# A selective-scan stage whose Silu is computed from the hyperbolic tangent, split over three engines

## The chip, the cores and the metric

One core of one Trainium2 chip runs the whole program. Its five engines work side by side and meet only at semaphores: TensorE (PE in the profile, with PEld for its weight loads), VectorE (DVE), ScalarE (ACT), GpSimd (POOL) and the queue engine SyncE (SP). The metric is the device time of one execution in microseconds, lower is better. Times of the kernel before agree within 0.05% from run to run.

## What is computed

The program is one layer stack on an input of 4 sequences of 1024 tokens with 128 features: a state-space block (the scan), a mixture of experts, an attention block, and the mixture once more. The change lies in the first block:

```python
xBC = jax.nn.silu(_causal_depthwise_conv(xBC, conv_w, conv_b))   # 512 channels, 4 taps
x, Bm, Cm = xBC[..., :256], xBC[..., 256:384], xBC[..., 384:]
h = h * exp(dt * A) + (dt * x) outer Bm                          # token by token, 4 heads
y = (h contracted with Cm) + D * x
y = y * silu(z);  y = y * rsqrt(mean(y * y) + eps) * norm_w;  out = y @ W_out.T
```

Silu is v * sigmoid(v). It equals (v/2) * (1 + tanh(v/2)), which is the form that the changed kernel uses.

## The kernel before

`mamba_scan` (from L237) does the scan in 8 chunks of 128 tokens. A chunk has 4 units, one for each sequence b = 0 to 3, so that there are 32 units, and a step of every engine handles one unit. In a step an engine does pieces that belong to different units: what is still to come, what is current, and what is finishing. The text calls a step by its b, and each engine's queue is fixed by the order in its `step` function. Inside the loop nothing is scheduled at run time: an engine that meets an unfulfilled wait holds up all that stands behind it in its queue.

The causal convolution runs ahead of the rest. Its items are the 4 slices m = 0 to 3 of 128 channels of a chunk, each 128 channels by 4 sequences by 128 tokens (128x512). TensorE projects an item (`in_proj`, L399) seven units ahead. ScalarE copies it from PSUM (`pre_copy`, L494) and makes the first tap (L496). VectorE adds three taps (`tap`, L598), the last of them into `acc`. Then ScalarE applies Silu, `silu` at L504, from `acc` into one of two buffers `xs`.

TensorE's step (L458) is `front` of the next unit (transposes of `xs`, L410, and the product at L411), `in_proj`, `back` of the unit before (L431, L432, L435), `decays` of the next unit (L419, L420) and `outputs` (L449, L454). `front` of unit b = 0 of the next chunk, in step b = 3, waits for all four slices of `xs`. `back` waits for the scores of VectorE, for `xscaled` of GpSimd and for VectorE's `y2`.

ScalarE's step (L545) is `tokens_first` (L511), `pre_copy`, `decays` (Exp, L517), `out_transpose` (L522), `squares` (L531) and `out_proj` (L543). At the end of step b = 1 it does the four Silus of the next chunk. Silu and Exp each need a table load on ScalarE when the other was used last.

VectorE's step (L638) is a tap, the masked scores (L608), a tap, `from_state` (L617), the last tap, `output` (L636) and `next_state` (L627). GpSimd's step (L723) is `gated` for the unit two before (y3 at L704, y4 at L708) and then `scaled` (L720), which makes the three scaled forms of x that `back` reads in TensorE's next step.

SyncE loads parts of the running sums for `decays`, nine small loads for a chunk (`load_t`, `load_i`). For the first chunk GpSimd issues four of them (L751 to L753).

The order around the change, in the code before:

```python
def silu(n, s):
    if known(n, 2, CHUNKS):
        act.wait_ge(state_psum, (n - 1) * NB)
    for m in range(CONV_CHUNKS):
        act.wait_ge(conv_tap, (n * CONV_CHUNKS + m + 1) * HIST)
        nc.scalar.activation(xs[s][:, m, :, :], acc[:, m, :, :], ACT.Silu).then_inc(xs_ready, 1)
...
    if b == 1 and known(n, 0, CHUNKS - 1):       # last in ScalarE's step
        silu(n + 1, 1 - s)
...
for stage, d in ((gated, -GATED), (scaled, 0)):  # GpSimd's step
```

Of the kernel before, what the change touches and what calls it, by code (L numbers as in the profile page):

```python
# [17 lines left out]
P = 128  # L18
# [218 lines left out]
def mamba_scan(nc, sh, args):  # L237
    X, hT, zs = sh.X, sh.hT, sh.zs
    with ExitStack() as ctx:
# [39 lines left out]
        far_ready = sem("far_ready")  # L279
# [3 lines left out]
        hist_clear = sem("hist_clear")  # L283
        first_tap = sem("first_tap")
        xs_ready = sem("xs_ready")
        seg_signs = sem("seg_signs")
# [4 lines left out]
        seg_first = sem("seg_first")  # L291
# [80 lines left out]
        FIRST_IN = (LOADS_T // 2 + 1) * 16  # L372

        @block.sync
        def _(sp):
            sp.dma_start(seg_t[:].rearrange("r s b h t -> r (s b) (h t)"),
                         args["seg_signs"].unsqueeze(1).broadcast_to([SEG_ROWS, 2 * NB, SSM_HEADS * P])).then_inc(seg_signs, 16)
            sp.wait_ge(seg_step, 7)
            sp.dma_start(sh.cum_dram, parts[:].rearrange("p q x t -> p (q x t)")).then_inc(parts_out, 16)
            sp.wait_ge(seg_signs, 16)  # L380
            sp.wait_ge(far_ready, 3)
            sp.wait_ge(parts_out, 16)
            for n in range(CHUNKS):
                if n >= 2:
                    sp.wait_ge(decay_psum, (n - 1) * NB)
                for h in range(SSM_HEADS if n else SSM_HEADS // 2):
                    for q in range(2):
                        load_t(sp, n, h, q, seg_in)
                load_i(sp, n, seg_in)
                sp.wait_ge(seg_in, FIRST_IN + n * CHUNK_LOADS * 16)  # L390

        @block.tensor
        def _(pe):
# [20 lines left out]
            def decays(unit):  # L414
                n, b, s = unit
                if b == 0:
                    pe.wait_ge(seg_in, n * (CHUNK_LOADS * 16) + FIRST_IN)
# [58 lines left out]
            pe.wait_ge(far_ready, 2)  # L476
            pe.wait_ge(cum_exp, 3)
            pe.wait_ge(seg_first, LOADS_T // 2 * 16)
# [7 lines left out]
        def _(act):  # L486
            def pre_copy(item):
# [3 lines left out]
                if odd:  # L491
                    act.wait_ge(hist_clear, 1)
# [6 lines left out]
            def silu(n, s):  # L499
                if known(n, 2, CHUNKS):  # L500
                    act.wait_ge(state_psum, (n - 1) * NB)
                for m in range(CONV_CHUNKS):
                    act.wait_ge(conv_tap, (n * CONV_CHUNKS + m + 1) * HIST)
                    nc.scalar.activation(xs[s][:, m, :, :], acc[:, m, :, :], ACT.Silu).then_inc(xs_ready, 1)  # L504
# [40 lines left out]
            def step(unit):  # L545
                n, b, s = unit
                for stage, d in ((tokens_first, FRONT_AHEAD), (pre_copy, ITEMS_AHEAD), (decays, DECAY_AHEAD),
# [3 lines left out]
                if b == 1 and known(n, 0, CHUNKS - 1):  # L551
                    silu(n + 1, 1 - s)

            dtx = sh.dtx[:].rearrange("p t h -> p (t h)")
            pre_copy((0, 0, 0))
# [5 lines left out]
            pre_copy((0, 1, 0))  # L561
            act.wait_ge(sp_dve, 2)
# [19 lines left out]
        def _(dve):  # L582
            def tap(k):
                def stage(item):
# [10 lines left out]
                    if k == HIST:  # L595
                        dve.wait_ge(xs_ready, less(j, CONV_CHUNKS - 1))
# [41 lines left out]
            def step(unit):  # L638
                item = ITEMS_AHEAD - 1

# [12 lines left out]
            dve.wait_ge(hist_clear, 1)  # L653
# [25 lines left out]
            taps(3)  # L679
            for m in range(2):  # L680
                nc.vector.tensor_scalar(Wn[:, m, :], sh.W_outT[:, m, :], sh.norm_w[:, m:m + 1], None,
                                        ALU.mult).then_inc(wn_ready, 1)
            taps(4)
            dve.wait_ge(cum_exp, 3)
# [12 lines left out]
        def _(pool):  # L697
# [25 lines left out]
            def step(unit):  # L723
                for stage, d in ((gated, -GATED), (scaled, 0)):
# [24 lines left out]
            pool.wait_ge(seg_signs, 16)  # L749
            pool.wait_ge(parts_out, 16)  # L750
# [1035 lines left out]
def attn_groups(nc, sh, args):  # L1786


    with ExitStack() as ctx:
# [21 lines left out]
        split_turn = sem("split_turn")  # L1811
# [6 lines left out]
        mask_turn = sem("mask_turn")  # L1818
# [118 lines left out]
        def _(pool):  # L1937
# [9 lines left out]
            def split(g):  # L1947
# [5 lines left out]
                nc.gpsimd.sem_inc(split_turn, 1)  # L1953
# [4 lines left out]
                nc.gpsimd.sem_inc(split_turn, 1)  # L1958
# [4 lines left out]
            def mask(g, u):  # L1963
                kind = UNITS[u][0]
                pool.wait_ge(s_taken, score_event(g, LAST_BANK[u]) + 1)
                nc.gpsimd.sem_inc(mask_turn, 1)
# [473 lines left out]
```

## Time and profile before

| | |
|---|---|
| time, median of 3 runs | 1331.07 us (1330.6 to 1331.22) |
| time of the profiled execution | 1329.93 us |
| its span | 1328.1 us, so 1.8 us lie around the span |
| TensorE busy | 1113.3 us (84%) |
| VectorE busy | 972.0 us (73%) |
| ScalarE busy | 862.0 us (65%) |
| GpSimd busy | 542.1 us (41%) |
| the scan in the span | about 37 to 219 us |
| in it (182 us), busy | TensorE 158.8, VectorE 138.2, ScalarE 147.0, GpSimd 101.3 us |

A timeline line has start, duration, engine, source line, operation, output and inputs, and in brackets the idle time of the engine just before it with what ended that. A line that ends in x4 merges four instructions in a row. Two instructions of one engine overlap a little, so that the next one starts somewhat before the end of the last. Shares over the whole span say little on the scan, which takes 14% of it.

### The profile page before, as it was taken

Reading aid. Unit: us, or ns where it says so; the run is one execution under the profiler, and the core shown is the slowest. Engines: PE = TensorE matmul, PEld = TensorE weight load, DVE = VectorE, ACT = ScalarE, POOL = GpSimd, SP = SyncE. Lnnn points to the kernel's source line nnn. Section 1 sums busy time; section 2 is a strip of 40 time slices with the busy share of each in tenths; the row PEclk is TensorE's granted clock in tenths of the full one; section 3 lists DMA queues with packets and bytes.
Section 4 is the critical chain, followed back from the end, with each engine's and each line's share of the span. In section 5 each row is a group of like instructions: output and inputs, shape, how many; then the busy total and the mean of one; then the engine's idle time right before and its main releaser. Section 6 shows DMA issues by size and latency. Waiting matters only on the chain. (4 is left out here: it accounts for less than half of the span.)

```text
span 1328.1 us, 34211 instructions
## 1 busy us (share of the span) xinstructions
PE 1113.3 (84%) x9718; PEld 780.7 (59%) x9719; DVE 972.0 (73%) x2252; ACT 862.0 (65%) x2057; POOL 542.1 (41%) x628
## 2 busy tenths in 40 slices
PE   5699995869999974557998998989999878999991
PEld 4367674659999972322333333333333748999991
DVE  5688875876666656669997997979980795666666
ACT  4788885436666644432886887878887735666660
POOL 0356662056777761121221222221322046777771
PEclk9799996679999996665998999989999798999995
DMA  4000001601111114841112111211200341111117
GB/s 120 22 5 2 3 3 40 252 21 46 51 50 51 50 55 137 252 157 26 28 39 42 28 28 39 40 28 29 51 4 26 127 153 39 51 51 51 49 52 197
DMA packets 83431, 82.91 MB, mean 62 GB/s; under 512 B 17802, under 2 KB 68118, under 8 KB 83322
## 3 DMA queue, kind: packets, MB, share of 16 engines
q1 hardware_dynamic: 68730, 57.90, 15.5%
q0 software_dynamic: 10368, 21.53, 5.6%
q10 hardware_dynamic: 4224, 2.10, 0.5%
q8 instruction: 60, 0.98, 0.3%
q14 instruction: 49, 0.40, 0.1%
HBM read 51.99 MB, written 29.43 MB: 61 GB/s over the span
## 5 line engine op out<-in xcount | busy, mean ns | idle before, releaser
L2201 DVE TENSOR_REDUCE ag_cand<-ag_pM 128x8 f32<-128x1024 f32 (+2 forms) x288 | 339.1, 1220 | 33.9 <-PE ag_pM L2020 20.3
L2157 ACT ACTIVATE ag_Pt<-ag_pS 128x512 f32<-128x512 f32 x576 | 309.3, 601 | 83.6 <-PE ag_pS L2046 77.7
L2046 PE MATMUL ag_pS<-a_q,a_k 51*128 51x512 bf16 (+3 forms) x768 | 188.5, 337 | 11.8 <-issue 10.7
L2020 PE MATMUL ag_pM<-a_k,a_q 48*128 48x128 bf16 (+3 forms) x1152 | 174.1, 291 | 16.0 <-DVE ag_cand L2201 10.5
L2086 PE MATMUL ag_pO<-ag_Pt,a_vg 128*32 128x256 f32 (+2 forms) x2304 | 180.3, 396 | 0.4 <-POOL ag_Pt L1975 0.4
L784 POOL DMA_INDIRECT f_xg<-h_rows,f_source x152 | 149.3, 982 | 62.4 <-issue 36.6
L1975 POOL TENSOR_SCALAR_AFFINE_SELECT ag_Pt<-ag_Pt 128x512 f32<-128x512 f32 (+1 forms) x96 | 75.7, 789 | 230.2 <-ACT ag_Pt L2157 229.0
L2046 PEld LDWEIGHTS ag_pS<-a_q,a_k 51*128 51x128 bf16 x768 | 56.7, 95 | 140.3 <-ACT ag_Pt L2157 113.1
L1478 DVE SCALAR_TENSOR_TENSOR f2e_act_r<-f2e_pA,f2e_w,f2e_gl 128x128 f32<-128x128 f32 x228 | 66.0, 345 | 33.1 <-ACT f2e_gl L1432 31.6
L1478 DVE SCALAR_TENSOR_TENSOR f1e_act_r<-f1e_pA,f1e_w,f1e_gl 128x128 f32<-128x128 f32 x228 | 66.0, 345 | 31.1 <-ACT f1e_gl L1432 31.1
L1344 POOL DMA_INDIRECT results<-f2e_yb,f_row x76 | 75.6, 995 | 31.7 <-issue 21.7
L2020 PEld LDWEIGHTS ag_pM<-a_k,a_q 48*128 48x128 bf16 x1152 | 65.3, 98 | 39.2 <-DVE ag_cand L2201 29.3
L1344 POOL DMA_INDIRECT results<-f1e_yb,f_row x76 | 75.5, 994 | 31.3 <-issue 22.2
L2086 PEld LDWEIGHTS ag_pO<-ag_Pt,a_vg 128*32 128x32 f32 x2304 | 48.6, 109 | 66.1 <-issue 42.0
L1393 PE MATMUL f1e_pY<-f_We,f1e_act_r 128*128 x456 | 65.2, 279 | 4.3 <-DVE f1e_yb L1487 2.8
L1393 PE MATMUL f2e_pY<-f_We,f2e_act_r 128*128 x456 | 65.2, 279 | 4.0 <-issue 2.1
L1432 ACT ACTIVATE f2e_gl<-f2e_pG,f2e_w 128x128 f32<-128x128 f32 x228 | 66.7, 362 | 1.7 <-PE f2e_pG L1366 1.5
L1432 ACT ACTIVATE f1e_gl<-f1e_pG,f1e_w 128x128 f32<-128x128 f32 x228 | 66.7, 362 | 1.6 <-PE f1e_pG L1366 1.5
L1366 PE MATMUL f2e_pG<-f2e_xT,f2e_w 128*128 128x128 f32 x456 | 64.8, 279 | 0.0
L1458 DVE COPY f1e_w<-f_W 128x518 f32 x76 | 37.3, 490 | 37.1 <-PE f1e_pA L1366 19.1
L1366 PE MATMUL f2e_pA<-f2e_xT,f2e_w 128*128 128x128 f32 x456 | 64.4, 278 | 0.0
L1366 PE MATMUL f1e_pG<-f1e_xT,f1e_w 128*128 128x128 f32 x456 | 64.0, 277 | 0.0
(360 smaller groups left out, 2489.2 us busy)
## 6 DMA issues: line engine op xcount, KB each, us to landing
f_W<-in_We SPq DMA_DIRECT2D x8, 1152.0 KB, 11.1
qk_parts<-a_part SPq DMA_DIRECT2D x16, 384.0 KB, 3.1
a_q<-qk_parts SPq DMA_DIRECT2D x28, 192.0 KB, 3.8
a_k<-qk_parts SPq DMA_DIRECT2D x28, 192.0 KB, 4.3
f_We<-in_We SPq DMA_DIRECT2D x8, 576.0 KB, 12.3
all_big<-results SPq DMA_DIRECT2D x16, 256.0 KB, 3.3
qk_parts<-a_part SPq DMA_DIRECT2D x16, 256.0 KB, 3.6
f2e_back<-results SPq DMA_DIRECT2D x16, 256.0 KB, 5.5
```

What stands on the lines that cost most here:

```text
L784: nc.gpsimd.indirect_dma_start(sh.xg[j % UNROLL][:], None, sh.h_dram, bass.IndirectOffsetOnAxis(ap=sh.source[:, j:j + 1], axis=0)).then_in ...
L1344: nc.gpsimd.indirect_dma_start(sh.results, bass.IndirectOffsetOnAxis(ap=sh.row[:, j:j + 1], axis=0), yb[j % 2][:], None).then_inc(y_out[j ...
L1366: t = nc.tensor.matmul(p[:, k, :], w1[u][:, m * P:(m + 1) * P], xT[s][:], start=True, stop=True)
L1393: t = nc.tensor.matmul(pY[:, 0:D], act_r[s][:, k, :], sh.We2[:, ds(e, 1), k, :].rearrange("p a d -> p (a d)"), start=(k == 0), stop=(k == ...
L1432: t = nc.scalar.activation(gl[s][:, k, :], pG[s][:, k, :], ACT.Gelu, bias=w[:, BE1 + k:BE1 + k + 1])
L1478: t = nc.vector.scalar_tensor_tensor(act_r[s][:, k, :], pA[s][:, k, :], w[:, BE1 + KR + k:BE1 + KR + k + 1], gl[s][:, k, :], ALU.add, ALU. ...
L1975: nc.gpsimd.affine_select(diag, diag, pattern, ALU.is_ge, zero, base=0, channel_multiplier=-1).then_inc(masked, 1)
L2020: t = nc.tensor.matmul(pM[p][:, r, at * P:(at + count) * P], q[s][rows, j, qt * P:(qt + 1) * P], k[s][rows, j, first * P:(first + count) * ...
L2046: return nc.tensor.matmul(out[:, at * P:at * P + n], k[s][lanes, j, kt * P:(kt + 1) * P], q[s][lanes, j, tiles.start * P:tiles.stop * P], ...
L2086: t = nc.tensor.matmul(pO[32 * h:32 * h + 32, cols[0] * P:cols[1] * P], vg[s][:, key, h, :], src[:, at * P:at * P + n], start=first, stop= ...
L2157: nc.scalar.activation(Pt[u % UNIT_SLOTS][:, r, :], pS[slot][:], ACT.Exp, scale=SCALE).then_inc(s_taken, 1)
L2201: nc.vector.tensor_reduce(out, src, AX, ALU.max).then_inc(m_taken, 1)
```

## The change

The convolution's weights and bias are halved once by GpSimd, so that `acc` holds v/2. ScalarE takes the tangent of `acc`. For slices 1 and 3 VectorE then forms (tanh + 1) * acc in one instruction. For slices 0 and 2 ScalarE adds the one (Identity with a bias) after its own tangent has ended, and GpSimd multiplies by `acc`. The four slices no longer come together at the end of step b = 1: slices 1 and 0 stand at the very beginning of step b = 1, slices 3 and 2 at the beginning of step b = 2, on all three engines. Ahead of the loop the first chunk's slices are put between other work. All nine loads of the first chunk now come from SyncE, and GpSimd issues none. A few semaphores are merged; those of the attention block that are renamed are only counted up and nobody waits for them.

```diff
+        def times_half(eng, engine, n, s, m):
+            x = xs[s][:, m, :, :]
+            eng.wait_ge(tanh_ready, tangents(n, m))
+            if m % 2:
+                engine.scalar_tensor_tensor(x, x, 1.0, acc[:, m, :, :], ALU.add, ALU.mult).then_inc(xs_odd, 1)
+            else:
+                engine.tensor_tensor(x, x, acc[:, m, :, :], ALU.mult).then_inc(xs_even, 1)
+        SILU_AT = {1: (1, 0), 2: (3, 2)}
...
# SyncE
-                for h in range(SSM_HEADS if n else SSM_HEADS // 2):
+                for h in range(SSM_HEADS):
...
# TensorE, front
-                    pe.wait_ge(xs_ready, (n + 1) * CONV_CHUNKS)
+                    pe.wait_ge(xs_even, (n + 1) * 2)
+                    pe.wait_ge(xs_odd, (n + 1) * 2)
...
# ScalarE
+            def tangent(n, s, m):
+                if m == 1 and known(n, 2, CHUNKS):
+                    act.wait_ge(state_psum, (n - 1) * NB)
+                act.wait_ge(conv_tap, (n * CONV_CHUNKS + m + 1) * HIST)
+                x = xs[s][:, m, :, :]
+                nc.scalar.activation(x, acc[:, m, :, :], ACT.Tanh).then_inc(tanh_ready, 1)
+                if m % 2 == 0:
+                    act.wait_ge(tanh_ready, tangents(n, m) - 1)
+                    nc.scalar.activation(x, x, ACT.Identity, bias=sh.ones[:, 0:1]).then_inc(tanh_ready, 1)
...
             def step(unit):
                 n, b, s = unit
+                for m in SILU_AT.get(b, ()) if known(n, 0, CHUNKS - 1) else ():
+                    tangent(n + 1, 1 - s, m)
...
-                if b == 1 and known(n, 0, CHUNKS - 1):
-                    silu(n + 1, 1 - s)
...
             pre_copy((0, 1, 0))
+            tangent(0, 0, 0)
...
-            silu(0, 0)
+            tangent(0, 0, 1)
+            tangent(0, 0, 2)
             pre_copy((1, 0, 1))
+            tangent(0, 0, 3)
...
# VectorE, first in its step (and for the first chunk after taps(3) and taps(4))
+                for m in SILU_AT.get(b, ()) if known(n, 0, CHUNKS - 1) else ():
+                    if m % 2:
+                        times_half(dve, nc.vector, n + 1, 1 - s, m)
...
# GpSimd, first in its step
+                for m in SILU_AT.get(b, ()) if known(n, 0, CHUNKS - 1) else ():
+                    if m % 2 == 0:
+                        times_half(pool, nc.gpsimd, n + 1, 1 - s, m)
...
+            nc.gpsimd.tensor_scalar(sh.conv_w[:], sh.conv_w[:], 0.5, None, ALU.mult).then_inc(cleared, 1)
+            nc.gpsimd.tensor_scalar(sh.conv_b[:], sh.conv_b[:], 0.5, None, ALU.mult).then_inc(cleared, 1)
...
+            times_half(pool, nc.gpsimd, 0, 0, 0)
...
-            for h in range(SSM_HEADS // 2, SSM_HEADS):
-                for q in range(2):
-                    load_t(pool, 0, h, q, seg_first)
+            times_half(pool, nc.gpsimd, 0, 0, 2)
```

## Rows read from the trace of the kernel before

**Rows 1.** Groups by line, scan only: count, busy us and mean ns.
```profile
L504 ACT ACT_TABLE_LOAD x8 | 10.3, 1283 | 0.1
```

**Rows 2.** Timeline of TensorE: the same instruction in four steps in a row.
```profile
109.77 0.39 PE L419 MATMUL m_pD<-m_seg_t,m_seg_i 48*128 48x512 bf16 x1
...
114.83 0.37 PE L419 MATMUL m_pD<-m_seg_t,m_seg_i 48*128 48x512 bf16 x1 [0.25 <-DMA m_seg_i<-cum_parts]
...
120.18 0.39 PE L419 MATMUL m_pD<-m_seg_t,m_seg_i 48*128 48x512 bf16 x1
...
124.65 0.39 PE L419 MATMUL m_pD<-m_seg_t,m_seg_i 48*128 48x512 bf16 x1
```

**Rows 3.** Timeline of ScalarE: end of a step, next step's start, the Silus.
```profile
108.95 2.19 ACT L504 ACTIVATE m_xs<-m_acc 128x512 f32<-128x512 f32 x4
...
121.59 0.37 ACT L522 COPY m_yT<-m_pO 128x256 f32<-128x256 f32 x1
...
122.41 0.49 ACT L511 COPY m_xB<-m_pT 128x384 f32<-128x384 f32 x1
```

**Rows 4.** Timeline of VectorE: one operation in two steps, b = 3 and b = 0.
```profile
114.89 0.69 DVE L608 TENSOR_TENSOR m_M<-m_decay,m_pT 128x512 f32<-128x512 f32 x1 [1.24 <-ACT m_decay L517]
...
118.90 0.68 DVE L608 TENSOR_TENSOR m_M<-m_decay,m_pT 128x512 f32<-128x512 f32 x1
```

**Rows 5.** Timeline of TensorE: start of a step b = 1, and its back.
```profile
121.28 0.36 PEld L410 LDWEIGHTS m_pT<-all_ident,m_xs 128*128 128x128 f32 x3
...
122.80 1.00 PE L431 MATMUL m_pY<-m_xf,m_M 128*128 128x64 f32 x8
```

**Rows 6.** Timeline of GpSimd: scaled in the same step b = 1.
```profile
123.41 1.47 POOL L720 TENSOR_TENSOR m_xf<-m_xB,m_coef 128x768 f32<-128x768 f32 x1
```

**Rows 7.** Timeline at the end of the scan, where TensorE waits for GpSimd.
```profile
204.50 0.72 POOL L708 TENSOR_TENSOR m_y<-m_y,m_zs 128x256 f32<-128x256 f32 x1 [0.78 <-ACT m_sq L531]
205.19 1.47 POOL L720 TENSOR_TENSOR m_xf<-m_xB,m_coef 128x768 f32<-128x768 f32 x1
206.62 0.72 POOL L704 TENSOR_TENSOR m_y<-m_y,m_xf 128x256 f32<-128x256 f32 x1
206.75 1.08 PE L431 MATMUL m_pY<-m_xf,m_M 128*128 128x64 f32 x8 [0.82 <-POOL m_xf L720]
207.41 0.72 POOL L708 TENSOR_TENSOR m_y<-m_y,m_zs 128x256 f32<-128x256 f32 x1
```

**Rows 8.** Groups by line and shape: the nearest operations to the new ones.
```profile
L1986 POOL TENSOR_TENSOR all_X<-all_X,all_bo 128x512 f32<-128x512 f32 x8 | 9.8, 1256 | 0.0
L1754 ACT ACTIVATE a_part<-aq_pQ,all_bqk 128x512 bf16<-128x512 f32 x16 | 11.0, 687 | 25.2 <-PE aq_pQ L1768 25.2
L598 DVE SCALAR_TENSOR_TENSOR m_acc<-m_pre,m_conv_w,m_pX 128x512 f32<-128x512 f32 x32 | 23.6, 739 | 0.2
```

**Rows 9.** A later stage: one VectorE line (min/median/max ns), and GpSimd beside it.
```profile
L1219 DVE TENSOR_TENSOR all_big<-f1r_place_nos,f1r_slot_at x4: 1211/1841/3235, 266.1 to 280.3; 128x2048 bf16<-128x2048 bf16 x4
...
270.71 6.49 POOL L913 TENSOR_TENSOR f1r_token_at<-f1r_at_tile,all_choice_no 128x1216 bf16<-128x1216 bf16 x2 [1.36 <-DVE f1r_at_tile L1216]
...
271.89 3.23 DVE L1219 TENSOR_TENSOR all_big<-f1r_place_nos,f1r_slot_at 128x2048 bf16<-128x2048 bf16 x1
```

**Rows 10.** Timeline of TensorE: end of the first chunk, and around the last Silus.
```profile
81.48 0.39 PE L419 MATMUL m_pD<-m_seg_t,m_seg_i 48*128 48x512 bf16 x1
...
179.22 0.36 PEld L410 LDWEIGHTS m_pT<-all_ident,m_xs 128*128 128x128 f32 x3
...
183.84 1.08 PE L431 MATMUL m_pY<-m_xf,m_M 128*128 128x64 f32 x8
...
194.90 0.39 PE L419 MATMUL m_pD<-m_seg_t,m_seg_i 48*128 48x512 bf16 x1
```

**Rows 11.** Timeline: TensorE's last projection ahead of the loop; SyncE's loads for a chunk.
```profile
57.78 0.50 PEld L399 LDWEIGHTS m_pX<-m_hT,m_W_inT 128*128 128x128 f32 x2 [5.51 <-DVE m_acc L598]
...
110.56 2.48 SPq L362 DMA_DIRECT2D m_seg_t<-cum_parts  x8
```

More of the change, by code:

```diff
@@ L282, in mamba_scan @@
         conv_tap = sem("conv_tap")
-        hist_clear = sem("hist_clear")
+        cleared = sem("cleared")
         first_tap = sem("first_tap")
-        xs_ready = sem("xs_ready")
-        seg_signs = sem("seg_signs")
+        tanh_ready = sem("tanh_ready")
+        xs_even = sem("xs_even")
+        xs_odd = sem("xs_odd")
         seg_step = sem("seg_step")
@@ L371, in mamba_scan, with tangents @@
         CHUNK_LOADS = LOADS_T + 1
-        FIRST_IN = (LOADS_T // 2 + 1) * 16
+        def tangents(n, m):
+            first = isinstance(n, int) and n == 0
+            return n * (CONV_CHUNKS + 2) + ({0: 2, 1: 3, 2: 5, 3: 6} if first else {1: 1, 0: 3, 3: 4, 2: 6})[m]
+        def times_half(eng, engine, n, s, m):
[6 more added lines that the diff above has]
+        SILU_AT = {1: (1, 0), 2: (3, 2)}
         @block.sync
@@ L376, in _ @@
             sp.dma_start(seg_t[:].rearrange("r s b h t -> r (s b) (h t)"),
-                         args["seg_signs"].unsqueeze(1).broadcast_to([SEG_ROWS, 2 * NB, SSM_HEADS * P])).then_inc(seg_signs, 16)
+                         args["seg_signs"].unsqueeze(1).broadcast_to([SEG_ROWS, 2 * NB, SSM_HEADS * P])).then_inc(parts_out, 16)
+            sp.wait_ge(parts_out, 16)
             sp.wait_ge(seg_step, 7)
             sp.dma_start(sh.cum_dram, parts[:].rearrange("p q x t -> p (q x t)")).then_inc(parts_out, 16)
-            sp.wait_ge(seg_signs, 16)
-            sp.wait_ge(far_ready, 3)
-            sp.wait_ge(parts_out, 16)
+            sp.wait_ge(cleared, 6)
+            sp.wait_ge(parts_out, 32)
             for n in range(CHUNKS):
@@ L389, in _ @@
                 load_i(sp, n, seg_in)
-                sp.wait_ge(seg_in, FIRST_IN + n * CHUNK_LOADS * 16)
+                sp.wait_ge(seg_in, (n + 1) * CHUNK_LOADS * 16)
         @block.tensor
@@ L595, in stage @@
                     if k == HIST:
-                        dve.wait_ge(xs_ready, less(j, CONV_CHUNKS - 1))
+                        if known(item[0], 1, CHUNKS):
+                            dve.wait_ge(xs_odd if m % 2 else xs_even, item[0] * 2 + (m // 2 - 1))
                         out = acc[:, m, :, :]
@@ L639, in step @@
                 item = ITEMS_AHEAD - 1
+                n, b, s = unit
+                for m in SILU_AT.get(b, ()) if known(n, 0, CHUNKS - 1) else ():
+                    if m % 2:
+                        times_half(dve, nc.vector, n + 1, 1 - s, m)
                 for stage, d in ((tap(1), item), (scores, 0), (tap(2), item), (from_state, -BACK), (tap(3), item),
@@ L679, in _ @@
             taps(3)
+            times_half(dve, nc.vector, 0, 0, 1)
             for m in range(2):
@@ L683, in _ @@
             taps(4)
+            times_half(dve, nc.vector, 0, 0, 3)
             dve.wait_ge(cum_exp, 3)
@@ L723, in step @@
             def step(unit):
+                n, b, s = unit
+                for m in SILU_AT.get(b, ()) if known(n, 0, CHUNKS - 1) else ():
+                    if m % 2 == 0:
+                        times_half(pool, nc.gpsimd, n + 1, 1 - s, m)
                 for stage, d in ((gated, -GATED), (scaled, 0)):
@@ L1810, in attn_groups @@
         m_joined = sem("m_joined")
-        split_turn = sem("split_turn")
+        pool_turn = sem("pool_turn")
         split_step = sem("split_step")
@@ L1965, in mask @@
                 pool.wait_ge(s_taken, score_event(g, LAST_BANK[u]) + 1)
-                nc.gpsimd.sem_inc(mask_turn, 1)
+                nc.gpsimd.sem_inc(pool_turn, 1)
                 if kind == "middle":
```

31 lines of the change are left out of this document (10 added, 21 removed).

## The prediction

> **What bounds the kernel now.** I read the page's slices first, to find the scan, then the groups by line in it, then the timeline of each engine over one chunk, and last the waits. ScalarE loads the Silu table eight times at 1.28 us [rows 1], and the Exp table once after each of the seven Silu groups of the loop. That looks like 19 us to be had. But the timeline of TensorE says how much of it counts. One instruction, repeated in each step, comes 4.47 us after the last where nothing is late, and 5.06 and 5.35 us after it in the two steps that follow the Silus [rows 2]. The 4.47 us are TensorE's own length of a step: in it matmul follows matmul. (The row names a DMA as what ended a wait; that load had been issued a chunk earlier, and what came last was ScalarE's Exp, late behind the second table load.) So a chunk loses 0.59 + 0.88 = 1.47 us to the Silus, and no more. ScalarE's lump of load, four Silus (2.19 us [rows 3]) and load takes 4.75 us, of which ScalarE's idle time in the other steps hides the rest. The loss comes by way of VectorE, which waits 1.24 us for the Exp [rows 4] and then needs its own pace, 4.01 us from step to step [rows 4] against TensorE's 4.47, to catch up.
>
> The sum is made against the profiled execution (1329.93 us, 1.8 us of it outside the span). The median of the runs lies 1.14 us above it, and I add the difference to the median. A measurement of this kernel can tell about 0.2% (2.7 us) from no change.
>
> **The change, part by part.** ScalarE: a chunk loses 2 x 1.28 + 2.19 = 4.75 us and gets four tangents and two Identities. A tangent I price as a Silu, 0.61 us, with 0.52 us from start to start (four take 2.19 [rows 3]). An Identity of 128x512 with a bias took 0.69 [rows 8]; a plain function of that size takes 0.61, so the bounds are close and I take 0.69. No row shows a tangent, so none shows whether it needs a load beside Exp. The scan's loop runs Copy, Identity, Square and Exp without any load between them, so I take none; the other case is a rival.
>
> The Trainium skill, page "ScalarE: Activation LUTs", section "Table sets: the hidden batching unit", lists tanh in the table set of exp. By that rule the loads go, as taken here; no row of this case can show it yet.
>
> VectorE: two products a chunk, 0.74 us each [rows 8], 0.66 net of overlap. GpSimd: two products of 128x512, priced by an addition of that size, 1.256 us [rows 8]; the bounds are its 256-element product, 0.72, and its 768-element one, 1.47 [rows 7].
>
> Now the place, which decides. I count from U, the start of TensorE's step b = 1 (121.28 [rows 5]). ScalarE ends the step before with three instructions that start at U + 0.31, as TensorE's output is ready only then, and comes to the new step at U + 1.13 (121.59 and 122.41 [rows 3]). There the tangents of slices 1 and 0 now start, at 1.13 and 1.65. The second ends at 2.26, the Identity that waits for it runs from 2.30 to 3.00. GpSimd's product starts at 3.09, with a wake-up of 0.09 (205.19 + 1.47 to 206.75 [rows 7]). **Behind that wait stand y3, y4 and scaled in GpSimd's queue.** The product takes 1.25, y3 to y4 0.79, y4 to scaled 0.69, scaled 1.47 [rows 7]: scaled ends at 3.09 + 1.25 + 0.79 + 0.69 + 1.47 = 7.29. Before, it ended at 3.60 (123.41 + 1.47 [rows 6]). TensorE's back of this unit stands in the next step, 1.52 us after that step's start [rows 5], so at U + 4.475 + 1.52 = 6.00. With the wake-up it can start at 7.38: **TensorE waits 1.38 us**. The 2.3 us of room that GpSimd had are gone.
>
> Step b = 2, counted from its own start V. ScalarE's lump in b = 1 is 1.8 us long, but ScalarE had idled ahead of the Exp, so it comes to step b = 2 at V + 1.44. Tangents at 1.44 and 1.96, Identity to 3.31, product from 3.40 on GpSimd (free since 7.29 - 4.475 = 2.82), then y3 at 4.65, y4 at 5.44, scaled 6.13 to 7.60, TensorE from 7.69. It is due at V + 4.475 + 1.38 + 1.52 = 7.38 and waits 0.31 us. Its front, which needs all of xs, starts at V + 5.86 and finds slice 2 done at 4.66.
>
> VectorE in b = 1: its first tap started at about U + 0.96 (118.90 + 4.01 [rows 4] is its next L608, and a tap of 0.66 stands ahead of that); now the product waits for the tangent until 1.83 and the tap starts at 2.5. The third tap ends at 5.5, so that in_proj would be 0.5 us late; that lies inside the 1.38. Tangent 3 needs that same tap and finds it done 0.35 us earlier. In b = 2 VectorE's product waits 0.1 us at most, and by step b = 0 its taps are in time again, as TensorE's late steps give it 1.7 us. So the late Exp and the lag of VectorE, which cost 1.47, are gone, and 1.38 + 0.31 = 1.69 comes from GpSimd: **+0.22 us a chunk**, in five chunks +1.1.
>
> A rule on the ports: rows show VectorE's product of two SBUF operands at 1.21 us alone, and at 3.23 us when GpSimd was in a product of its own [rows 9]. The new VectorE product has two SBUF operands, the taps have one. In b = 2 it falls on scaled (V + 1.35 to 2.82) and would start 0.7 us later. VectorE has that room, so it stays out of the sum.
>
> The Trainium skill, page "SBUF — State Buffer", section "SBUF: two separate sides", calls the port that the two share an exclusive lock, where the second to come blocks until the first is done. By that rule GpSimd would also wait for VectorE, which is the third rival below; the trace agrees with it for VectorE, whose 3.23 us are a wait and then 1.21.
>
> The first chunk has shorter steps, as TensorE does no outputs yet, so the same lateness is less hidden: by the same steps I get the end of it (81.48 [rows 10]) 0.9 us later. The last group has no in_proj in the steps behind it, so back of step b = 2, at 183.84, stands only 4.62 after the start of step b = 1 at 179.22 [rows 10], not 6.00; the chain holds it until 7.3 after that start, +2.7. Part of this replaces what the Silus cost there, and 194.90 [rows 10] becomes about 196.5: +1.6.
>
> Ahead of the loop: the tangent of slice 0 and its Identity stand before the Ln, whose result VectorE then gets when it gets there anyway; cover gone, 1.4 us would count. One table load of four goes. TensorE's last projection, which waits for VectorE [rows 11], can start 0.3 us sooner, as ScalarE copies its input sooner. SyncE issues nine loads instead of five at 0.31 us each (2.48 / 8 [rows 11]) while that projection is still awaited or runs, so moving GpSimd's four costs nothing; without that cover it would be 4 x 0.31 = 1.2 us. GpSimd's halving of the weights and its first two products fall where it waited. Sum ahead of the loop: -0.3. The renamed semaphores: nothing.
>
> **Sum:** -0.3 + 0.9 + 1.1 + 1.6 = +3.3 us, so 1331.07 + 3.3 = 1334.4 us. With GpSimd's product at its ends (0.72 or 1.47) each of the seven groups moves by -0.53 or +0.21: -0.4 to +4.8, so 1330.7 to 1335.9 us.
>
> **The rivals.**
>
> Faster: GpSimd's chain is not what TensorE waits for. It decides if scaled of step b = 1 ends before U + 5.9, so if the chain is 1.4 us shorter than I add it up. For it: GpSimd is the least busy engine. Against: it is one queue, and each link has a row. Then only VectorE's 0.5 us is left of the 1.47, a gain of 0.97 in six groups and 0.3 ahead of the loop: -6, so 1325 us. Chance 0.18.
>
> Slower: VectorE does not catch up. In a chunk it has 4 x 0.47 = 1.9 us of room and gets 1.3 of products, 1.0 of waits and, by the rows on the port, 0.7. If the last tap of step b = 3 then ends over 0.8 us later than I have it, the 0.88 us of the step after stays as it is today: +0.88 in six groups, +5.3 on the forecast, so 1339.7 us. Chance 0.17.
>
> GpSimd waits for the port too: in b = 2 VectorE's product, started at V + 2.82 behind scaled, would hold GpSimd's until 3.56 instead of 3.40. GpSimd's two products beside VectorE's took 6.49 us together [rows 9]; whether a wait is in that, the row can't say. 0.16 in seven groups is +1.1, so 1335.5 us. Chance 0.08.
>
> The tangent needs its own table: the change doesn't remove the loads but doubles them. Each group starts 1.28 later, which goes to back one to one: at least 7 x 1.28 = 9 more, 1343 us or above. Chance 0.05.
>
> **How the numbers follow.** The forecast has 0.52. Its own range, 1330.7 to 1335.9, lies on both sides of 1333.7, the bound of slower by 0.2%: I give 0.28 to slower, 0.22 to the same and 0.02 to faster. With the rivals in their order: slower 0.28 + 0.16 + 0.06 + 0.05 = 0.55, same 0.22 + 0.01 + 0.02 = 0.25, faster 0.18 + 0.02 = 0.20. The range takes in the forecast's bounds and most of the slower rival, and goes below to the start of the faster one: 1328.0 to 1339.5 us.
>
> **What would show it.** Right: no table load between the first Exp and the last one in the loop; L419's distances 4.47, then about 5.85 and 4.8, then 4.47; TensorE's wait ahead of back in step b = 2 ends with GpSimd's scaled; GpSimd idles some 3 us ahead of its first product. Wrong: distances of 4.47 in b = 2; a wait for VectorE's taps in b = 0; loads at the tangents.

## The result, and the profile after

The changed kernel takes 1336.53 us (median of 6 runs, 1334.36 to 1344.14) against 1330.87 us (6 runs, 1328.93 to 1332.0): a ratio of 1.0052, 95% interval 1.0036 to 1.0068, so 4.8 to 9.0 us slower. Its profiled execution took 1334.36 us, 4.4 more than that of before.

The groups by line of the scan show that the intended saving is there: count, busy us, mean ns, and idle time ahead with what ended it.

```profile
L384 POOL TENSOR_TENSOR m_xs<-m_xs,m_acc 128x512 f32<-128x512 f32 x16 | 20.7, 1293 | 36.7 <-ACT m_xs L520 36.6
L533 ACT ACTIVATE m_decay<-m_pD 128x512 f32<-128x512 f32 x32 | 19.0, 595 | 26.5 <-PE m_pD L435 26.5
L517 ACT ACTIVATE m_xs<-m_acc 128x512 f32<-128x512 f32 x32 | 18.7, 636 | 0.8 <-DVE m_acc L619 0.8
L382 DVE SCALAR_TENSOR_TENSOR m_xs<-m_xs,m_acc 128x512 f32<-128x512 f32 x16 | 15.3, 957 | 8.3 <-ACT m_xs L517 8.1
...
L520 ACT ACTIVATE m_xs<-m_xs,all_ones 128x512 f32<-128x512 f32 x16 | 11.6, 722 | 0.5
...
L517 ACT ACT_TABLE_LOAD x1 | 1.3, 1283 | 0.0
```

The eight loads of [rows 1] are one, and none stands between the first Exp and the last one of the loop. But GpSimd (L384) idled 36.7 us ahead of its sixteen products, and nearly all of that ended with ScalarE's Identity (L520).

The timeline of one chunk shows what that does. First TensorE, then ScalarE, GpSimd and VectorE of the same step b = 1 and the next one; the last row is from the last group.

```profile
121.59 0.39 PE L434 MATMUL m_pD<-m_seg_t,m_seg_i 48*128 48x512 bf16 x1
126.06 0.39 PE L434 MATMUL m_pD<-m_seg_t,m_seg_i 48*128 48x512 bf16 x1
130.22 1.08 PE L446 MATMUL m_pY<-m_xf,m_M 128*128 128x64 f32 x8 [0.95 <-issue]
132.15 0.39 PE L434 MATMUL m_pD<-m_seg_t,m_seg_i 48*128 48x512 bf16 x1
...
136.99 0.39 PE L434 MATMUL m_pD<-m_seg_t,m_seg_i 48*128 48x512 bf16 x1
...
141.46 0.39 PE L434 MATMUL m_pD<-m_seg_t,m_seg_i 48*128 48x512 bf16 x1
...
123.82 1.16 ACT L517 ACTIVATE m_xs<-m_acc 128x512 f32<-128x512 f32 x2
125.02 0.72 ACT L520 ACTIVATE m_xs<-m_xs,all_ones 128x512 f32<-128x512 f32 x1
...
125.81 1.28 POOL L384 TENSOR_TENSOR m_xs<-m_xs,m_acc 128x512 f32<-128x512 f32 x1 [4.08 <-ACT m_xs L520]
127.04 0.74 POOL L731 TENSOR_TENSOR m_y<-m_y,m_xf 128x256 f32<-128x256 f32 x1
127.96 0.73 POOL L735 TENSOR_TENSOR m_y<-m_y,m_zs 128x256 f32<-128x256 f32 x1 [0.18 <-POOL m_y L731]
128.66 1.46 POOL L747 TENSOR_TENSOR m_xf<-m_xB,m_coef 128x768 f32<-128x768 f32 x1
...
124.50 0.69 DVE L382 SCALAR_TENSOR_TENSOR m_xs<-m_xs,m_acc 128x512 f32<-128x512 f32 x1 [0.85 <-ACT m_xs L517]
...
129.34 1.33 DVE L382 SCALAR_TENSOR_TENSOR m_xs<-m_xs,m_acc 128x512 f32<-128x512 f32 x1 [0.15 <-ACT m_xs L517]
...
189.57 1.08 PE L446 MATMUL m_pY<-m_xf,m_M 128*128 128x64 f32 x8 [2.78 <-POOL m_xf L747]
```

L434 is the L419 of [rows 2]. Its distances are 4.47, 6.09, 4.84 and 4.47 us, where they were 4.47, 5.06, 5.35 and 4.47: the step behind the table loads is better by half a microsecond, the one ahead of it worse by one. The GpSimd rows are the chain that the prediction wrote down: scaled ends at 128.66 + 1.46 = 130.12, where in [rows 6] it ended 3.60 us after the start of the step, and TensorE's back (L446) starts at 130.22. The row calls the end of its wait "issue", but it starts 0.10 us behind scaled, and in the last group, where the wait is 2.78 us, the releaser is named: scaled, L747.

For the comparisons below the start of this TensorE instruction cuts the scan into parts. Each column is worked out from one profiled execution; "first" is the first five steps, "a chunk" the mean of the next five groups of four, "last" the last six steps. The last two columns are the timed runs; each ratio is to the kernel before, run beside that kernel (medians 1330.87 us for after, 1330.95 for E0 to E3, 1331.17 for E4 to E7, 1331.88 for E8 to E10; E0 is the kernel after again).

| kernel | loop starts at | first | a chunk | last | last start | median, us | ratio to before (95%) |
|---|---|---|---|---|---|---|---|
| before | 59.78 | 21.70 | 19.33 | 24.02 | 202.14 | | |
| after | 59.60 | 22.31 | 19.83 | 25.91 | 206.95 | 1336.53 | 1.0036 to 1.0068 |
| after, again | 59.23 | 22.08 | 19.83 | 25.90 | 206.34 | 1337.16 | 1.0026 to 1.0059 |
| E1 tangent only | 59.87 | 19.53 | 17.89 | 21.73 | 190.60 | 1318.62 | 0.9870 to 0.9917 |
| E2 GpSimd doesn't wait | 58.91 | 22.86 | 18.72 | 23.52 | 198.90 | 1330.72 | 0.9976 to 1.0009 |
| E3 GpSimd's product last | 59.53 | 22.37 | 19.64 | 25.09 | 205.19 | 1334.00 | 1.0010 to 1.0041 |
| E4 last, and mid-step | 59.05 | 23.36 | 18.43 | 23.56 | 198.11 | 1325.95 | 0.9941 to 0.9974 |
| E5 last, VectorE first | 58.83 | 22.25 | 20.09 | 28.17 | 209.68 | 1336.68 | 1.0035 to 1.0064 |
| E6 mid-step only | 58.49 | 21.94 | 20.41 | 27.04 | 209.50 | 1339.88 | 1.0036 to 1.0078 |
| E7 all on VectorE | 58.76 | 23.21 | 19.67 | 24.86 | 205.19 | 1333.93 | 1.0007 to 1.0036 |
| E8 third tangent early | 58.88 | 20.70 | 18.44 | 23.68 | 195.44 | 1325.51 | 0.9941 to 0.9969 |
| E9 both behind taps | 58.73 | 21.22 | 19.03 | 27.05 | 202.16 | 1331.80 | 0.9980 to 1.0014 |
| E10 half a product | 58.35 | 22.53 | 19.28 | 27.59 | 204.88 | 1332.25 | 0.9982 to 1.0018 |

The scan of the changed kernel is later by -0.18 + 0.61 + 5 x 0.50 + 1.89 = 4.8 us. TensorE's granted clock is not the reason: from 64 us to the last start it is 1.00 in both kernels. In some of the other runs it was not. It fell to 0.50, the lower of its two levels (1.2 instead of 2.4 GHz), in the last group of E3, E5, E6, E9 and E10 and in two chunks of E6, and it stood there longer than elsewhere in the first part of E2, E4, E7 and E10. So the columns "first" and "last" hold the clock as well as the order of the work; the chunks hold the order alone, except in E6.

### The profile page after: what moved, and what is told of

Read it like the earlier page. It is cut to its first block and busy times, and to the rows that moved or that the text cites. A ratio compares the mean times of both kernels' runs of the same rounds, so it can differ in the third digit from the quotient of the medians.

```text
span 1332.5 us, 34270 instructions
## 1 busy us (share of the span) xinstructions
PE 1111.8 (83%) x9718; PEld 779.8 (59%) x9719; DVE 985.0 (74%) x2268; ACT 854.7 (64%) x2058; POOL 560.3 (42%) x642
## 5 line engine op out<-in xcount | busy, mean ns | idle before, releaser
L1396 PE MATMUL f1e_pA<-f1e_xT,f1e_w 128*128 128x128 f32 x456 | 64.6, 279 | 0.0
```

The costliest lines, as they stand in the source:

```text
L1396: t = nc.tensor.matmul(p[:, k, :], w1[u][:, m * P:(m + 1) * P], xT[s][:], start=True, stop=True)
```

## The experiments

The theory was: GpSimd's queue behind its wait for ScalarE's Identity is what TensorE waits for. The main rival was VectorE, whose queue waits too. Three runs took the change apart, and the kernel after ran once more beside them.

**The kernel after again.**

> The kernel after unchanged, for its scatter beside the others on one chip: 1334 to 1337 with the mean granted clock at 0.903 to 0.904; where a run is over 1339, theory says its mean granted clock is at 0.900 or less and its steps between decays in the scan are the same.

1337.16 us (12 runs, 1333.19 to 1340.27). The profiled execution happened to be the longest, 1340.27 us at a mean granted clock of 0.899; its chunks are the same 19.83 us. The median is just above the 1334 to 1337 expected; the two runs above 1339 have mean granted clocks of 0.897 and 0.899, as expected. The windows show where part of the 6 us came from. Each row has a stretch, its length, the busy time of TensorE, its weight loads, VectorE, ScalarE and GpSimd, then the granted clock of TensorE, the share of time in which the DMA engines were busy, and their GB/s. They are the attention and the first part of the second mixture, of the profiled execution of after and then of this one.

```profile
631.90:1029.30 397.40, 363.52 (x4441) 148.63 (x4440) 324.03 (x335) 317.33 (x612) 92.21 (x169) 0.97 0.15 30
1029.30:1084.70 55.40, 47.19 (x281) 37.29 (x282) 41.10 (x139) 31.26 (x62) 5.64 (x3) 0.85 0.52 182
```

```profile
632.70:1032.40 399.70, 365.68 (x4440) 149.41 (x4440) 324.11 (x335) 317.32 (x612) 92.13 (x169) 0.97 0.14 30
1032.40:1089.00 56.60, 49.03 (x282) 39.57 (x283) 41.49 (x139) 31.36 (x62) 5.75 (x3) 0.82 0.51 178
```

2.3 and 1.2 us of the difference lie here, long after the scan, the second at a granted clock of 0.82 against 0.85. Another 1.4 us lie between the scan and the first of these stretches and 1.7 behind the second. So single times of this program scatter by several us for reasons outside the change, and the parts of the scan are the sharper measure. The kernel before scatters too: 29 runs beside these took 1325.38 to 1336.02 us, so that the 0.05% of its first three runs was too narrow a measure. What sets the clock in these stretches stays open.

**E1: only the table loads away.**

```diff
-    nc.scalar.activation(xs[s][:, m, :, :], acc[:, m, :, :], ACT.Silu).then_inc(xs_ready, 1)
+    nc.scalar.activation(xs[s][:, m, :, :], acc[:, m, :, :], ACT.Tanh).then_inc(xs_ready, 1)
```

> The kernel before with Tanh in place of Silu in the scan and nothing else (left out: the multiplication of the tangent by the sums and the added one, so the gate's product takes the bare tangent). It removes the table loads and adds no instruction. If a load is worth what TensorE's decays show (1.47 us in each of five chunks, about as much in the first chunk, 1.4 to 2.3 in the last group, some 0.3 ahead of the loop), about 11 us below the kernel before: 1320, between 1317 and 1322. If every removed load counts with its own length, 19 us: 1312. If the loads lay beside other work, no change.

1318.62 us, 12.3 below the kernel before, and the scan ends 11.5 us earlier. TensorE's timeline has one distance left:

```profile
101.77 0.39 PE L419 MATMUL m_pD<-m_seg_t,m_seg_i 48*128 48x512 bf16 x1
106.24 0.39 PE L419 MATMUL m_pD<-m_seg_t,m_seg_i 48*128 48x512 bf16 x1
110.72 0.39 PE L419 MATMUL m_pD<-m_seg_t,m_seg_i 48*128 48x512 bf16 x1
115.19 0.39 PE L419 MATMUL m_pD<-m_seg_t,m_seg_i 48*128 48x512 bf16 x1
```

A chunk is 17.89 us, 4 x 4.47. So the loads cost 1.4 us a chunk of TensorE's time, as its distances said, and 11.5 us over the whole scan, not the 19 us that ScalarE spent on them. In the chunks TensorE is now at its own pace, so no arrangement of the change could make them shorter.

**E2: GpSimd's products without the wait.** They multiply `acc` by itself into a spare tile; size and place in the queue stay. TensorE's front now waits for the Identities in place of these products, and VectorE's last tap waits for them too.

```diff
+            if m % 2 == 0:
+                eng.wait_ge(conv_tap, (n * CONV_CHUNKS + m + 1) * HIST)
+                engine.tensor_tensor(spare[:, m // 2, :, :], acc[:, m, :, :], acc[:, m, :, :], ALU.mult).then_inc(xs_even, 1)
+                return
...
```

> The kernel after, with GpSimd's two products of a chunk on data that are ready from the start (acc times acc into a spare tile of the same size), so that its queue doesn't wait for ScalarE's Identity (left out: the multiplication by the tangent in the even slices). Theory (GpSimd's queue behind that wait makes the scaled states of the second step late): the step of 6.08 us between decays goes to about 4.9, the chunk from 19.85 to about 18.4, the kernel to 1325 to 1328. Rival (VectorE behind its longer step is what TensorE waits for): the steps stay at 19.8 and the time within 2 us of the kernel after.

The timeline: TensorE's same instruction, its late projection, and a VectorE and a GpSimd product that met.

```profile
105.22 0.39 PE L439 MATMUL m_pD<-m_seg_t,m_seg_i 48*128 48x512 bf16 x1
110.26 0.39 PE L439 MATMUL m_pD<-m_seg_t,m_seg_i 48*128 48x512 bf16 x1
114.89 0.39 PE L439 MATMUL m_pD<-m_seg_t,m_seg_i 48*128 48x512 bf16 x1
119.36 0.39 PE L439 MATMUL m_pD<-m_seg_t,m_seg_i 48*128 48x512 bf16 x1
...
126.06 1.13 PE L418 MATMUL m_pX<-m_hT,m_W_inT 128*128 x2 [0.30 <-DVE m_acc L626]
...
122.27 0.83 DVE L387 SCALAR_TENSOR_TENSOR m_xs<-m_xs,m_acc 128x512 f32<-128x512 f32 x1 [0.85 <-ACT m_xs L522]
...
122.51 1.93 POOL L754 TENSOR_TENSOR m_xf<-m_xB,m_coef 128x768 f32<-128x768 f32 x1
```

The step of 6.09 us is 5.04, and what ends TensorE's wait in it is now VectorE's last tap. A chunk goes from 19.83 to 18.72: GpSimd's wait is worth 1.1 us a chunk, and VectorE's lateness, hidden inside it, 18.72 - 17.89 = 0.8. (The product of `acc` with itself also took less, 1.04 us for 1.28. That decides nothing: scaled ends at 124.44, and TensorE's back starts at 127.02.) The theory holds for the chunk; the expected 18.4 was too good by part of VectorE's share. The time missed: 1330.72 us, as the kernel before, though the scan of the profiled execution ends 3.2 us earlier; the interval reaches down to -3.2. The products also show something new: VectorE's began first, and GpSimd's scaled then took 1.93 us in place of 1.47.

**E3: GpSimd's product last in its step.**

```diff
-                for m in SILU_AT.get(b, ()) if known(n, 0, CHUNKS - 1) else ():
-                    if m % 2 == 0:
-                        times_half(pool, nc.gpsimd, n + 1, 1 - s, m)
                 for stage, d in ((gated, -GATED), (scaled, 0)):
...
+                for m in SILU_AT.get(b, ()) if known(n, 0, CHUNKS - 1) else ():
+                    if m % 2 == 0:
+                        times_half(pool, nc.gpsimd, n + 1, 1 - s, m)
```

> The kernel after, with GpSimd's product placed last in its step, behind the product with z and the scaled states, nothing else moved. Theory: the scaled states are no longer late, but the even slice of the second step is finished some 0.9 us after front wants it, in the fourth step; a chunk of about 19.3, as before the change, and a time of 1329 to 1333. Rival (VectorE is what TensorE waits for): the time within 2 us of the kernel after.

1334.0 us, 3 below the kernel after, 1.0 above what was expected. A chunk is 19.64, not 19.3. The wait for scaled is gone, and front waits 0.96 us for the product of slice 2, as expected. What the expectation left out is VectorE: as in E2, its last tap is late for the projection, and the step ahead of front's is 5.14 us long instead of 4.47. In GpSimd's queue ahead of that product, y4 (L735) took 0.98 us instead of 0.73 beside VectorE's product.

```profile
128.15 1.13 PE L413 MATMUL m_pX<-m_hT,m_W_inT 128*128 x2 [0.40 <-DVE m_acc L619]
...
133.30 0.52 PE L425 MATMUL m_pT<-all_ident,m_xs 128*128 128x128 f32 x3 [0.96 <-POOL m_xs L384]
...
129.12 0.69 DVE L382 SCALAR_TENSOR_TENSOR m_xs<-m_xs,m_acc 128x512 f32<-128x512 f32 x1
...
129.42 0.98 POOL L735 TENSOR_TENSOR m_y<-m_y,m_zs 128x256 f32<-128x256 f32 x1 [0.18 <-POOL m_y L731]
```

**E10: half of GpSimd's product.** If the chain through GpSimd is added up rightly, a shorter link must come back one to one.

```diff
-                engine.tensor_tensor(x, x, acc[:, m, :, :], ALU.mult).then_inc(xs_even, 1)
+                engine.tensor_tensor(x[:, 0:NB // 2, :], x[:, 0:NB // 2, :], acc[:, m, 0:NB // 2, :], ALU.mult).then_inc(xs_even, 1)
```

> The kernel after with GpSimd's products on half of the slice (256 of 512 elements; left out: the multiplication of the other half of the even slices). Theory (GpSimd's queue sets the two late steps): the product takes 0.72 instead of 1.28, the step of 6.08 us goes to about 5.5, that of 4.84 to 4.5 to 4.8, a chunk of 19.0 to 19.3, and the time 3 to 5 us below the kernel after, 1331.5 to 1333.5. Rival (something else ends last): steps and time within 1 us of the kernel after.

In the chunks it does. The product takes 0.73 instead of 1.28 us, the step 5.53 instead of 6.08, a chunk 19.28 instead of 19.83, the kernel 1332.25 us. The step behind stays at 4.85, where 4.5 to 4.8 was expected: its scaled comes 0.55 us sooner too, but so does the start from which that step counts.

```profile
123.69 0.73 POOL L384 TENSOR_TENSOR m_xs<-m_xs,m_acc 128x256 f32<-128x256 f32 x1 [4.07 <-ACT m_xs L520]
...
127.55 1.08 PE L446 MATMUL m_pY<-m_xf,m_M 128*128 128x64 f32 x8 [0.40 <-issue]
```

The last group went the other way, from 25.91 to 27.59 us. TensorE's wait for scaled is shorter there as well, 2.24 us where the kernel after waits 2.78. But behind it the granted clock fell, and the same matmuls took 1.76 us instead of 1.08 (timeline, and one row of the windows):

```profile
185.26 1.76 PE L446 MATMUL m_pY<-m_xf,m_M 128*128 128x64 f32 x8 [2.24 <-POOL m_xf L747]
```

```profile
188.80:194.00 5.20, 5.20 (x26) 4.21 (x25) 1.95 (x7) 2.12 (x7) 3.14 (x4) 0.66 0.00 0
```

**E6: VectorE's products in mid-step, GpSimd left as in the change.**

```diff
-                for m in SILU_AT.get(b, ()) if known(n, 0, CHUNKS - 1) else ():
-                    if m % 2:
-                        times_half(dve, nc.vector, n + 1, 1 - s, m)
...
+                    if i == 3 and known(n, 0, CHUNKS - 1):    # ahead of from_state
+                        for m in SILU_AT.get(b, ()):
+                            if m % 2:
+                                times_half(dve, nc.vector, n + 1, 1 - s, m)
```

> The kernel after with VectorE's products in mid-step, nothing else moved; GpSimd's products still stand first in its step behind the wait for ScalarE. Theory: VectorE's lateness lay inside GpSimd's, so the step of 6.08 us stays at 5.9 or above, the chunk at 19.6 to 19.9, the time within 2 us of the kernel after. Rival (VectorE sets the chunk): a chunk under 18.5, 1328 or below.

No gain, as the theory said: VectorE no longer waits for the tangent, and the last three chunks take 19.93, 19.85 and 19.77 us, as in the kernel after. VectorE's product now meets GpSimd's own, which takes 1.48 us instead of 1.28:

```profile
126.79 0.68 DVE L382 SCALAR_TENSOR_TENSOR m_xs<-m_xs,m_acc 128x512 f32<-128x512 f32 x1
...
127.14 1.48 POOL L384 TENSOR_TENSOR m_xs<-m_xs,m_acc 128x512 f32<-128x512 f32 x1 [4.08 <-ACT m_xs L520]
```

The mean of 20.41 us comes from the first two chunks, 21.28 and 21.20 us. In them TensorE's granted clock fell to 0.50 behind waits of 1.57 and 1.48 us, so that four matmuls of 0.61 us took 1.06. Behind the same wait in the third chunk it did not fall:

```profile
89.26 1.08 PE L446 MATMUL m_pY<-m_xf,m_M 128*128 128x64 f32 x8 [1.57 <-DVE m_M L629]
92.76 1.06 PE L469 MATMUL m_pO<-m_Wn,m_yT 128*128 128x128 f32 x4
...
131.73 1.08 PE L446 MATMUL m_pY<-m_xf,m_M 128*128 128x64 f32 x8 [1.57 <-DVE m_M L629]
```

The time, 1339.88 us, is the median of only five runs (1331.41 to 1341.14), of which the profiled one was the fastest. That it lies some 3 us above the kernel after is not clear of the scatter.

**E4: the same work in another order.** If the waits in the queues cost and not the work, both queues must be put right at once.

```diff
 # ScalarE, step b = 1: tangents 0, 2, 1, then the Identities of 0 and 2; step b = 2: tangent 3
+                if known(n, 0, CHUNKS - 1):
+                    for m in {1: (0, 2, 1), 2: (3,)}.get(b, ()):
+                        tangent(n + 1, 1 - s, m)
+                    for m in (0, 2) if b == 1 else ():
+                        plus_one(n + 1, 1 - s, m)
...
 # GpSimd, behind gated and scaled
+                for m in (0, 2) if b == 1 and known(n, 0, CHUNKS - 1) else ():
+                    times_half(pool, nc.gpsimd, n + 1, 1 - s, m)
 # VectorE: as in E6
```

> The kernel after in another order, the same work: in the second step of a chunk ScalarE does the tangents of slices 0, 2 and 1 and then both Identities, in the third only the tangent of slice 3; GpSimd does both its products at the end of the second step, behind the scaled states; VectorE does its products in mid-step, ahead of the state's part, where it has idled. Theory (what was lost is the waiting in the queues of GpSimd and VectorE, not the work): the scaled states of the second step end about 4.9 us after the step's start, those of the third about 5.9 after its own, against 6.0 wanted; steps between decays of 4.47 to 4.6, a chunk of 17.9 to 18.2, the last group some 1 us late; 1319 to 1324. Rival (VectorE's added work itself is too much, its spare time being 0.5 us a chunk after both products): a chunk of 18.5 or more and a time of 1326 or above.

1325.95 us: 5.2 us below the kernel before and 10 or 11 below the changed one. Much of the loss was waiting, as the theory said. But the size was too hopeful: a chunk is 18.43, at the very edge of the rival's 18.5 and 1326 us, so that VectorE's added work counts as well. The five chunks lie between 18.1 and 19.3, and the first part of the scan is the slowest of all these kernels. There one step took 7.59 us, in which (timeline, and one row of the windows):

```profile
71.09 1.77 DVE L382 SCALAR_TENSOR_TENSOR m_xs<-m_xs,m_acc 128x512 f32<-128x512 f32 x1
...
70.85 1.47 POOL L753 TENSOR_TENSOR m_xf<-m_xB,m_coef 128x768 f32<-128x768 f32 x1
...
72.97 0.52 PE L425 MATMUL m_pT<-all_ident,m_xs 128*128 128x128 f32 x3 [1.46 <-issue]
...
74.98 1.81 PE L446 MATMUL m_pY<-m_xf,m_M 128*128 128x64 f32 x8
```

```profile
74.90:78.40 3.50, 3.50 (x14) 2.74 (x12) 2.59 (x6) 1.34 (x2) 2.25 (x3) 0.53 0.04 8
```

VectorE's product met scaled, ended at 72.86, when GpSimd's scaled had been over for 0.54 us, and front waited for it. Then the granted clock fell to 0.53 and the same eight matmuls took 1.81 us instead of 1.00.

**E8: the product of slice 3 away from scaled.**

```diff
-                    for m in {1: (0, 2, 1), 2: (3,)}.get(b, ()):
+                    for m in (0, 2, 1) if b == 1 else ():
...
+                    if stage is pre_copy and b == 1 and known(n, 0, CHUNKS - 1):
+                        tangent(n + 1, 1 - s, 3)
...
-                    if i == 3 and known(n, 0, CHUNKS - 1):
+                    if (b, i) in ((1, 3), (2, 1)) and known(n, 0, CHUNKS - 1):   # slice 3 behind the first tap
```

> The reordered kernel of before (GpSimd's two products last in the second step, VectorE's in mid-step) with two moves: the tangent of slice 3 goes ahead of the Exp in ScalarE's second step, and VectorE's product of slice 3 stands behind its first tap in the third step, where GpSimd runs its two short products and not the scaled states. Theory (VectorE's product and a GpSimd product of SBUF operands exclude each other, and the 1.77 and 1.93 us that it took in the first and the fifth chunk were such waits): the product of slice 3 takes at most 1.4 us, the step of 7.59 us in the first chunk goes to about 4.0, that of 5.83 to about 4.5; 3 to 5 us below the reordered kernel, so 1321 to 1323. Rival (the first chunk's loss has another cause): its long step stays, and the time is within 1.5 us of 1326.

The product of slice 3 takes 0.80 to 0.95 us in all seven groups, the step of 7.59 us 4.97, that of 5.83 us 4.84, and the scan ends 2.7 us sooner than E4's. The time, 1325.51 us, is 6.4 us below the kernel before (ratio 0.9941 to 0.9969), not the 9 to 11 expected: the chunk is not shorter (18.44), because VectorE, with the product of slice 1 at 1.1 to 1.6 us, works without a pause through three of the four steps. In time it can't be told from E4, whose interval is 0.9941 to 0.9974; in the scan it is the shorter of the two.

**E9: both of VectorE's products in the third step.**

```diff
-                    if (b, i) in ((1, 3), (2, 1)) and known(n, 0, CHUNKS - 1):
-                        times_half(dve, nc.vector, n + 1, 1 - s, 2 * b - 1)
+                    if (b, i) in ((2, 1), (2, 2)) and known(n, 0, CHUNKS - 1):
+                        times_half(dve, nc.vector, n + 1, 1 - s, 2 * i - 1)
```

> As the run before, but VectorE's product of slice 1 also moves to the third step, behind the first tap, with the scores between it and the product of slice 3. Theory: the second step of GpSimd is free of collisions (scaled states of 1.47 us), the third has two, with the short products; GpSimd's scaled states of the third step end up to 0.6 us later; a chunk of 17.9 to 18.4, and a time within 1.5 us of the run before, 1320 to 1324. Rival (VectorE's lag decides): steps of 4.47 in the third step's successor, time below the run before by over 1 us.

Both expectations fall: 1331.8 us, a chunk of 19.03. (The last group, 27.05 us, also has the granted clock at 0.50 and shows no price of the order alone.) VectorE's second product takes 1.15 us beside GpSimd's y4, and the last tap behind the two is late for the projection:

```profile
129.83 1.13 PE L413 MATMUL m_pX<-m_hT,m_W_inT 128*128 x2 [0.61 <-DVE m_acc L627]
```

**E5: E4 with VectorE's products first in the step.** The edit is E4 without its VectorE part.

> The kernel of the run before (ScalarE's and GpSimd's order as there) but with VectorE's products first in its step, as the change has them. Theory: VectorE waits from about 1.4 to 2.9 us after the step's start for the third tangent and its taps run about 1 us behind what the projection wants in the third step, 0.2 in the fourth; a chunk of about 19.1; 1327 to 1331. Rival (such a wait of VectorE is hidden): as the run before.

1336.68 us and a chunk of 20.09: VectorE's wait is not hidden, so the rival falls, but the loss is twice what the theory gave. In the chunks, where the granted clock is 1.00, the wait for the third tangent was 1.99 us, not 1.5, and the product behind it had to wait for scaled as well:

```profile
105.42 1.22 DVE L382 SCALAR_TENSOR_TENSOR m_xs<-m_xs,m_acc 128x512 f32<-128x512 f32 x1 [1.99 <-ACT m_xs L516]
```

**E7: all four products on VectorE.** The Identities go, GpSimd has no product, and VectorE's stand in mid-step as in E6.

```diff
...
-            if m % 2:
-                engine.scalar_tensor_tensor(x, x, 1.0, acc[:, m, :, :], ALU.add, ALU.mult).then_inc(xs_odd, 1)
-            else:
-                engine.tensor_tensor(x, x, acc[:, m, :, :], ALU.mult).then_inc(xs_even, 1)
+            engine.scalar_tensor_tensor(x, x, 1.0, acc[:, m, :, :], ALU.add, ALU.mult).then_inc(xs_odd if m % 2 else xs_even, 1)
...
```

> The kernel after without the Identities and without GpSimd's products: VectorE does all four products of a chunk in mid-step, two in the second step, two in the third. Worked out: its step of 4.01 us four times and four products of 0.66 make 18.7 us against TensorE's 17.9, so a chunk of 18.7 if nothing waits, less where its lag has room in the steps behind; against 19.36 before the change a gain of 0.7 in six groups and more in the last: 1322 to 1328. Rival (the lag piles up and the steps behind the products run late as before): 19.3 or more, 1330 or above.

1333.93 us, a chunk of 19.67: the expectation of 18.7 fails. The rival's numbers (19.3 or more, 1330 or above) come out, but not its reason: no lag is carried on, as the two steps behind are 4.47 us. VectorE has almost no idle time left.

```profile
105.47 1.97 DVE L381 SCALAR_TENSOR_TENSOR m_xs<-m_xs,m_acc 128x512 f32<-128x512 f32 x2
...
111.37 1.69 DVE L381 SCALAR_TENSOR_TENSOR m_xs<-m_xs,m_acc 128x512 f32<-128x512 f32 x2
...
104.83 1.46 POOL L741 TENSOR_TENSOR m_xf<-m_xB,m_coef 128x768 f32<-128x768 f32 x1
```

A pair was priced at 1.3 us. The two pairs move what follows by 1.90 and 1.61 (105.47 to 107.37, 111.37 to 112.98), so 16.04 + 3.51 = 19.55 us. Even with GpSimd's products gone, its scaled is still there to collide with.

## Why the prediction was right, and where it was not

The sign and the mechanism held. Step by step:

- **The loads were worth 1.47 us a chunk, not their 19 us.** E1 gives 19.33 - 17.89 = 1.44, and 11.5 us for the whole scan.
- **The tangent needs no load beside Exp.** The trace has none. By the Trainium skill, page "ScalarE: Activation LUTs", section "Table sets: the hidden batching unit", that was to be expected; the trace agrees, with one load at the tangents of the whole scan and none at an Exp of the loop. The rival with a table of its own falls.
- **The prices.** A tangent 0.64 us (0.61 forecast), two in a row 1.16 (1.13), the Identity 0.72 (0.69), GpSimd's product 1.28 (1.25), VectorE's 0.69 alone (0.74). All close.
- **GpSimd's chain is the place.** E2 and E10 show it, the one by taking the wait away, the other by shortening one link: 0.55 us off the product took 0.55 off the step. The rival in which TensorE does not wait for this chain falls; the trace shows GpSimd idle 4.08 us ahead of the product where "some 3" was said.
- **The sum of the chain was too short**, and this is the main error. Scaled ended 7.43 us after the start of the step instead of 7.29: y3 to y4 takes 0.92 us here (127.04 to 127.96, with 0.18 of waiting on its own result), and the prediction took 0.79 from the last steps of the scan [rows 7]; the product starts 0.03 later than forecast, and the other links are within 0.02 of theirs. Then TensorE needs 1.93 us from a back that has waited to the next decays (130.22 to 132.15) where one that has not takes 1.85 (124.21 to 126.06). So the step lost 1.61 instead of 1.38, and a chunk +0.50 instead of +0.22. In five chunks that is 2.5 instead of 1.1.
- **VectorE's lateness lies inside GpSimd's.** E2 uncovers it: 0.8 us a chunk, 0.57 of it in one step (5.04 - 4.47; 0.5 was said) and the rest in the next. E6 shows that removing it alone gains nothing. The rival in which VectorE does not catch up falls: the step behind is 4.47 us in the kernel after.
- **The port.** VectorE's product in b = 2 took 1.33 us instead of 0.69 while scaled ran, and TensorE waited for no tap of VectorE behind it, as said. The rival in which GpSimd waits for it did not come about in the changed kernel (its product started 0.08 us behind the Identity and took 1.28), but E2, E3 and E6 show that GpSimd does wait when VectorE is first. The Trainium skill, page "SBUF — State Buffer", section "SBUF: two separate sides", has it as an exclusive lock; the runs agree in both directions.
- **The edges.** Ahead of the loop -0.18 (-0.3 said), in the first part +0.61 (+0.9), in the last +1.89 (+1.6).

The sum of +3.3 us was +4.8 in the scan; the medians differ by 5.7, with an interval from 4.8. That the time lies in the stated range is in part luck: the forecast's own range, which varied the size of GpSimd's product alone, ended at 1335.9 us, and 1336.53 is inside only because the range was widened for the rival in which VectorE does not catch up. That rival fell.

## What to carry to other kernels

Work taken off one engine comes back as a wait on another if the new instruction stands first in a queue and its input is ready late: here the same instructions were worth +5.7 us at the head of the queues and -6.4 at the places where GpSimd and VectorE had idled. Price a saving at the engine that bounds the stage (1.4 us a chunk of 4.75), and price a chain link by the rows of the very steps it will stand in. A VectorE product with both operands in SBUF and a GpSimd one should not be due at the same time.

## What the runs showed of the hardware

- A VectorE product of two SBUF operands takes 0.68 us alone and up to 1.93 beside a GpSimd one (E4); GpSimd's scaled takes 1.47 alone and up to 2.02 beside VectorE's (E4). The taps, with one operand in PSUM, take 0.72 to 0.76 us in the loops of all these runs, beside the same GpSimd work.
- TensorE's granted clock fell to 0.53 in the first chunk of E4 behind a wait of 1.46 us; the wait and the slower matmuls together made the step 7.59 us long, where it is 3.81 in E1. It also fell to 0.50 in E6 behind waits of 1.57 and 1.48 us, and in the last group of E10 behind one of 2.24. It stayed at 1.00 behind a wait of 1.57 us in a later chunk of E6 and behind one of 2.78 in the last group of the changed kernel. Why the one and not the other is open; the first part and the last group of the times above carry this risk.
- Two executions of the same kernel differed by 6 us, of which the scan had none.
